# A perceiver layer on one core: eight context row tiles and one unit of each dense block turned from plain float32 products into products of two halves

## The edit

- `early_values`: the first eight of the 16 context row tiles (blocks 0 and 1) are split. GpSimd rounds a row tile (`row_hi`) and subtracts (`row_lo`), four tiles before it computes the first inverse root and four after; the probabilities of those blocks are split too (`p_hi` by ScalarE, `p_lo` by VectorE). TensorE makes three float32r products per tile in place of one float32 product. The halves lie in weight slots 6 to 11 and in the tiles `aT_hi`, `aT_lo`, so the context units use 6 slots only.
- Dense blocks have no whole unit. The `aT_full` copy goes away, `aT_hi` and `aT_lo` take four tiles per block. VectorE makes the low of the last unit of each dense block, and of the second unit as well in the last three blocks; GpSimd makes the other lows.
- Sizes: 5 `raw` rooms for 6, 12 weight slots for 10, 5 whole and 7 split turned slots for 6 and 6, leads of 12, 9 and 8 (and 7 for VectorE's lows) for 14, 10 and 9, 12 units prepared for 16.
- Four small VectorE operations become `tensor_scalar` forms.

```diff
@@ -13,18 +13,19 @@
...
 TB = 4
-RAW_SLOTS = 6
+RAW_SLOTS = 5
 EARLY_SLOTS = 3
-WT_SLOTS = 10
+WT_SLOTS = 12
 TP_BANKS = 3
-WHOLE_SLOTS, TURN_SLOTS = 6, 6
-TURN_LEAD, HIGH_LEAD, LOW_LEAD = 14, 10, 9
+WHOLE_SLOTS, TURN_SLOTS = 5, 7
+TURN_LEAD, HIGH_LEAD, LOW_LEAD, DVE_LOW_LEAD = 12, 9, 8, 7
 REFILL = 12
-PREPARED = 16
+PREPARED = 12
 ATT_SLOTS = 4
...
 WARM_UP, WARM_NORM, WARM_LAST = 7, 6, 9
+CTX_SLOTS, SPLIT_ROWS = 6, 8
 EPS = 1e-5
...
@@ -65,13 +66,20 @@
...
             return 0
+        if kind == "dense":
+            return 0
         return WHOLE_MOST if kind in "kv" and i == 0 else WHOLE_LEAST
...
     whole = [u % TB < whole_units(u // TB) for u in range(NU)]
+
+    dve_low = [BLOCKS[u // TB][0] == "dense" and (u % TB == TB - 1 or u % TB == 1 and u // TB >= NB - 3)
+               for u in range(NU)]
+    n_dve_low = [sum(dve_low[:u]) for u in range(NU)]
     is_ctx = [u < NC for u in range(NU)]
...
     n_low = [n - NC for n in n_split]
+    n_pool_low = [n - d for n, d in zip(n_low, n_dve_low)]
     n_whole = [sum(whole[:u]) for u in range(NU)]
...
@@ -105,9 +113,8 @@
...
         o_sb = sb("o_sb", [P, G * P])
-        aT_full = sb("aT_full", [P, ATT_SLOTS, WHOLE_MOST, P])
-        aT_hi = sb("aT_hi", [P, ATT_SLOTS, TB - WHOLE_LEAST, P], F32R)
-        aT_lo = sb("aT_lo", [P, ATT_SLOTS, TB - WHOLE_LEAST, P], F32R)
+        aT_hi = sb("aT_hi", [P, ATT_SLOTS, TB, P], F32R)
+        aT_lo = sb("aT_lo", [P, ATT_SLOTS, TB, P], F32R)
         warm = sb("warm", [P, BW], BF16)
...
@@ -137,6 +144,21 @@
...
 
+        def wt_slot(n):
+
+            return n % CTX_SLOTS if n < NC else (n - NC) % WT_SLOTS
+
+
+        spare = [t[:].rearrange("p a h t -> p (a h t)") for t in (aT_hi, aT_lo)]
+        row_hi, row_lo = ([w[:, n, :] for n in range(CTX_SLOTS, WT_SLOTS)] + [t[:, n * BW:(n + 1) * BW] for n in range(2)]
+                          for w, t in zip((wt_hi, wt_lo), spare))
+        p_hi, p_lo = ([t[:, n * BW:(n + 1) * BW] for n in (2, 3)] for t in spare)
+        assert len(row_hi) == SPLIT_ROWS and ATT_SLOTS * TB * P >= 4 * BW
+
+        def split_tiles(b):
+
+            return max(0, min(TB, SPLIT_ROWS - TB * b))
+
         def raw_slot(b):
...
@@ -250,7 +276,14 @@
...
             else:
-                eng.wait_ge(turned_lo_ready, n_low[u] + 1)
+                wait_low(eng, u)
+
+        def wait_low(eng, u):
+
+            if dve_low[u]:
+                eng.wait_ge(dve_lo_ready, n_dve_low[u] + 1)
+            else:
+                eng.wait_ge(turned_lo_ready, n_pool_low[u] + 1)
 
...
@@ -263,7 +296,7 @@
...
             elif not whole[u] and n_low[u] >= TURN_SLOTS:
-                eng.wait_ge(turned_lo_ready, n_low[u] - TURN_SLOTS + 1)
+                wait_low(eng, split_units[n_split[u] - TURN_SLOTS])
 
...
@@ -351,15 +384,32 @@
...
                 for u in range(done[0], min(n, NU)):
-                    if not whole[u]:
+                    if not whole[u] and not dve_low[u]:
                         pool.wait_ge(turned_hi_ready, n_low[u] + 1)
-                        nc.gpsimd.tensor_tensor(wt_lo[:, n_split[u] % WT_SLOTS, :],
+                        nc.gpsimd.tensor_tensor(wt_lo[:, wt_slot(n_split[u]), :],
                                                 turned(u),
-                                                wt_hi[:, n_split[u] % WT_SLOTS, :].bitcast(F32),
+                                                wt_hi[:, wt_slot(n_split[u]), :].bitcast(F32),
                                                 ALU.subtract).then_inc(turned_lo_ready, 1)
...
 
+            def split_row(r):
+                b, t = divmod(r, TB)
+                if b == 0:
+                    pool.wait_ge(ctx0_landed[t], 16)
+                else:
+                    pool.wait_ge(raw_landed[b], raw_count(b))
+                nc.gpsimd.tensor_copy(row_hi[r], raw[:, b, t, :]).then_inc(row_hi_ready, 1)
+                pool.wait_ge(row_hi_ready, r + 1)
+                nc.gpsimd.tensor_tensor(row_lo[r], raw[:, b, t, :], row_hi[r].bitcast(F32),
+                                        ALU.subtract).then_inc(row_lo_ready, 1)
+
+
+            pool.wait_ge(norm_ready, 2)
+            for r in range(TB):
+                split_row(r)
             inverse_root(0)
+            for r in range(TB, SPLIT_ROWS):
+                split_row(r)
             lows_to(NC + PREPARED)
...
@@ -454,10 +504,7 @@
...
                     a, dst = i % ATT_SLOTS, dense
-                    if whole[u]:
-                        full = aT_full[:, a, c, :]
-                    else:
-                        hi, lo = aT_hi[:, a, c - whole_units(b), :], aT_lo[:, a, c - whole_units(b), :]
+                    hi, lo = aT_hi[:, a, c, :], aT_lo[:, a, c, :]
                     first, final = first and i == 0, final and i == NQ - 1
...
@@ -494,33 +541,25 @@
...
 
-                w = whole_units(NB - 1)
                 units = [TB * (NB - 1) + t for t in range(TB)]
...
                 def operands(t, s):
-                    at = n_split[units[t]] % WT_SLOTS
-                    return aT_hi[:, a, t - w, :], aT_lo[:, a, t - w, :], wt_hi[:, at, s], wt_lo[:, at, s]
+                    at = wt_slot(n_split[units[t]])
+                    return aT_hi[:, a, t, :], aT_lo[:, a, t, :], wt_hi[:, at, s], wt_lo[:, at, s]
 
...
                         pe.wait_ge(aT_hi_ready, NQ)
-                    for t in range(w, TB):
+                    for t in range(TB):
                         if n == 0:
...
                         hi, _, w_hi, w_lo = operands(t, s)
-                        nc.tensor.matmul(dst[:, s], hi, w_hi, start=(n == 1 and t == w), stop=False)
+                        nc.tensor.matmul(dst[:, s], hi, w_hi, start=(n == 1 and t == 0), stop=False)
                         nc.tensor.matmul(dst[:, s], hi, w_lo, start=False, stop=False)
...
                         pe.wait_ge(aT_ready, NQ)
-                    for t in range(w):
-                        if n == 0:
-                            wait_unit_ready(pe, units[t])
-                        mm = nc.tensor.matmul(dst[:, s], aT_full[:, a, t, :], turned(units[t])[:, s],
-                                              start=False, stop=False)
-                        if n == 1:
-                            mm.then_inc(unit_used, 1)
-                    for t in range(w, TB):
+                    for t in range(TB):
                         _, lo, w_hi, _ = operands(t, s)
...
@@ -534,9 +573,20 @@
...
                 pe.wait_ge(x_pT_copied, b + 1)
-                for t in range(TB):
+                n = split_tiles(b)
+                for t in range(n):
+                    pe.wait_ge(row_lo_ready, TB * b + t + 1)
+                    for half in (row_hi, row_lo):
+                        nc.tensor.matmul(x_early[:], p_hi[b][:, t * P:(t + 1) * P], half[TB * b + t],
+                                         start=(b == 0 and t == 0 and half is row_hi), stop=False)
+                for t in range(n, TB):
                     mm = nc.tensor.matmul(x_early[:], xpT_sb[:, b, t * P:(t + 1) * P], raw[:, b, t, :],
-                                          start=(b == 0 and t == 0), stop=(b == NCTX - 2 and t == TB - 1))
+                                          start=False, stop=(b == NCTX - 2 and t == TB - 1))
+                if n:
+                    pe.wait_ge(x_pT_lo_ready, b + 1)
+                for t in range(n):
+                    mm = nc.tensor.matmul(x_early[:], p_lo[b][:, t * P:(t + 1) * P], row_hi[TB * b + t],
+                                          start=False, stop=False)
                 mm.then_inc(x_pv_done, 1)
...
@@ -689,17 +739,22 @@
...
                     act.wait_ge(unit_transposed, u + 1)
-                    if u >= WT_SLOTS:
-                        act.wait_ge(unit_used, u - WT_SLOTS + 1)
-                    nc.scalar.activation(wt_hi[:, u % WT_SLOTS, :], tp_of[u][:], ACT.Copy).then_inc(hi_ready, 1)
+                    if u >= CTX_SLOTS:
+                        act.wait_ge(unit_used, u - CTX_SLOTS + 1)
+                    nc.scalar.activation(wt_hi[:, wt_slot(u), :], tp_of[u][:], ACT.Copy).then_inc(hi_ready, 1)
                 done[0] = max(done[0], min(n, NC))
...
                         act.wait_ge(unit_turned, n_turned[u] + 1)
-                        act.wait_ge(unit_used, split_units[n_split[u] - WT_SLOTS] + 1)
-                        nc.scalar.activation(wt_hi[:, n_split[u] % WT_SLOTS, :], turned(u),
+                        if n_low[u] >= WT_SLOTS:
+                            act.wait_ge(unit_used, split_units[n_split[u] - WT_SLOTS] + 1)
+                        elif n_low[u] >= CTX_SLOTS:
+                            act.wait_ge(x_pv_done, NCTX - 2)
+                        else:
+                            act.wait_ge(unit_used, NC)
+                        nc.scalar.activation(wt_hi[:, wt_slot(n_split[u]), :], turned(u),
                                              ACT.Copy).then_inc(turned_hi_ready, 1)
...
@@ -721,7 +776,12 @@
...
```

(56 more changed lines are left out.)

## The computation

```python
def _layernorm(x, axis=-1, eps=1e-05):
    m = jnp.mean(x, axis=axis, keepdims=True)
    v = jnp.var(x, axis=axis, keepdims=True)
    return (x - m) / jnp.sqrt(v + eps)
...
# x (1, 128, 512) f32, ctx_4096 (1, 2048, 512) f32, w_qkv (6144, 512) f32, w_dense (512, 4096) f32,
# W_gate, W_up (1792, 512) f16, W_down (512, 1792) f16
def _L0_xattn_ref(query, key):
    a = jnp.einsum('bqd,bkd->bqk', query, key)
    e = jax.nn.softmax(a, axis=-1)
    c = jnp.einsum('bqk,bkd->bqd', e, key)
    return c

def _L0_attn_ref(q, w_qkv, w_dense):       # 32 query heads, 8 key/value heads, head size 128
    qkv = q @ w_qkv.T
    ...
    scores = jnp.einsum('bskgd,btkd->bkgst', qh, kh) * scale
    scores = jnp.where(causal, scores, jnp.finfo(scores.dtype).min)
    probs = jax.nn.softmax(scores, axis=-1)
    attn = jnp.einsum('bkgst,btkd->bskgd', probs, vh)
    attn = attn.reshape(Bq, Sq, NHEADS * HEAD_D)
    return attn @ w_dense.T

def _L0_ffn_ref(x, W_gate, W_up, W_down):
    gate = jnp.einsum('bsh,mh->bsm', x, W_gate)
    up = jnp.einsum('bsh,mh->bsm', x, W_up)
    h = jax.nn.silu(gate) * up
    out = jnp.einsum('bsm,hm->bsh', h, W_down)
    return out

x = x + _L0_xattn_ref(_layernorm(x, axis=-1), ctx_4096)
x = x + _L0_attn_ref(_layernorm(x, axis=-1), L0_attn_w_qkv, L0_attn_w_dense)
x = x + _L0_ffn_ref(_layernorm(x, axis=-1), L0_ffn_W_gate, L0_ffn_W_up, L0_ffn_W_down)
```

## The kernel as it stood

| what | value |
|---|---|
| time, median of 3 runs | 157.5 us (157.27 to 157.59) |
| the profiled execution: its own time, its span | 157.32 us, 155.5 us |
| TensorE matmuls busy, granted clock | 149.6 us (96%), 1.00 |
| VectorE, ScalarE, GpSimd busy | 101.7, 96.2, 75.7 us (65%, 62%, 49%) |
| chain that ended last: TensorE's share | 82% |
| main DMA queue | 30.94 MB, 98.9% |
| GpSimd `wt_lo` subtraction | x58, 1289 ns each |
| VectorE low of a unit (`wt_lo`, context) | x16, 686 ns each |
| feed-forward down weight DMA, issue to landing | 9.6 us |

### One profiled run, no edit

How to read it: one execution, slowest core, us unless ns; L and a number is a source line. 1 busy time by engine, 2 the same in 40 slices (tenths; PEclk the granted TensorE clock), 3 DMA queues, 4 the chain that set the end, 5 groups by cost and what they waited for, 6 DMA issues and landing times.

```text
span 155.5 us, 2513 instructions
## 1 busy us (share of the span) xinstructions
PE 149.6 (96%) x817; PEld 110.2 (71%) x819; DVE 101.7 (65%) x254; ACT 96.2 (62%) x220; POOL 75.7 (49%) x70
## 2 busy tenths in 40 slices
PE   6799999999999999999999999999999998999993
PEld 2598887446656768878786877778697784455992
DVE  0778779798789195797878878887843245114232
ACT  3445559925028785996959869595977111997320
POOL 2010000599618779497796969879697101000000
DMA  5999999999999999999999999999999998000002
GB/s 143 318 393 347 219 227 228 226 227 228 227 228 227 224 228 224 225 227 223 225 226 223 224 227 220 219 223 212 250 237 238 236 261 181 4 0 0 0 2 67
DMA packets 66445, 31.36 MB, mean 202 GB/s; under 512 B 23040, under 2 KB 64256, under 8 KB 66432
## 3 DMA queue, kind: packets, MB, share of 16 engines
q1 hardware_dynamic: 66288, 30.94, 98.9%
q10 hardware_dynamic: 144, 0.26, 0.5%
HBM read 25.43 MB, written 0.26 MB: 165 GB/s over the span
## 4 chain that ended last, share of the span: by engine, by line
PE 82%; issue 7%; DMA 3%; DVE 2%; POOL 2%; ACT 1%; SPq 1%; POOLq 0%; DVEq 0%
PE bank L475 11%; PE bank L490 9%; PE bank L492 9%; PE bank L491 9%; PE bank L648 8%; PE bank L425 8%; PE bank L538 7%; PE bank L590 5%; PE bank L607 4%; PE bank L381 3%; DMA raw<-in_ctx 3%; PE bank L671 2%; PE bank L669 2%; POOL wt_lo L356 2%; PE bank L409 1%
## 5 line engine op out<-in xcount | busy, mean ns | idle before, releaser
L356 POOL TENSOR_TENSOR wt_lo<-turned_split,wt_hi 128x512 fp32r<-128x512 f32 x58 | 72.9, 1289 | 33.9 <-ACT wt_hi L702 33.7
L702 ACT ACTIVATE wt_hi<-turned_split 128x512 fp32r<-128x512 f32 x58 | 34.6, 622 | 4.0 <-PE bank L486 2.8
L831 DVE STREAM_TRANSPOSE turned_split<-raw 128x512 f32<-128x512 f32 x50 | 32.7, 683 | 0.0
L490 PE MATMUL bank<-wt_hi,xT_hi 128*128 128x512 f32 x44 | 22.6, 514 | 0.0
L772 ACT ACTIVATE p_sb<-p_sb,s_negmax 128x128 f32<-128x128 f32 x32 | 12.5, 391 | 8.8 <-DVE s_negmax L951 8.8
L492 PE MATMUL bank<-wt_hi,xT_lo 128*128 128x512 f32 x44 | 17.4, 395 | 0.0
L491 PE MATMUL bank<-wt_lo,xT_hi 128*128 128x512 f32 x44 | 17.2, 392 | 0.0
L694 ACT ACTIVATE wt_hi<-bank 128x512 fp32r<-128x512 f32 x16 | 9.3, 598 | 10.6 <-PE bank L381 6.8
L475 PE MATMUL bank<-turned_whole,xT_full 128*128 128x512 f32 x28 | 14.1, 595 | 0.1
L831 DVE STREAM_TRANSPOSE turned_whole<-raw 128x512 f32<-128x512 f32 x18 | 12.2, 681 | 1.5 <-DMA raw<-in_L_attn_w_dense 1.3
L838 DVE TENSOR_TENSOR wt_lo<-bank,wt_hi 128x512 fp32r<-128x512 f32 x16 | 10.7, 686 | 3.2 <-ACT wt_hi L694 3.2
(11 more groups left out here) (136 smaller groups left out, 294.0 us busy)
## 6 DMA issues: line engine op xcount, KB each, us to landing
raw<-in_L_attn_w_qkv SPq DMA_DIRECT2D x36, 256.0 KB, 6.8
raw<-in_L_attn_w_dense SPq DMA_DIRECT2D x32, 256.0 KB, 6.9
raw<-in_ctx SPq DMA_DIRECT2D x3, 1024.0 KB, 9.8
ffn_wt<-in_L_attn_w_qkv SPq DMA_DIRECT2D x12, 256.0 KB, 6.9
raw<-in_ctx SPq DMA_DIRECT2D x4, 256.0 KB, 4.0
x_sb<-in_x ACTq DMA_DIRECT2D x1, 256.0 KB, 3.7
out<-raw SPq DMA_DIRECT2D x2, 128.0 KB, 1.8
ffn_wt<-in_L_ffn_W_gate SPq DMA_TRANSPOSE x1, 13.2
```

Of the source, the lines that this page charges most:

```text
L356: nc.gpsimd.tensor_tensor(wt_lo[:, n_split[u] % WT_SLOTS, :], turned(u), wt_hi[:, n_split[u] % WT_SLOTS, :].bitcast(F32), ALU.subtract).th ...
L490: nc.tensor.matmul(dst[:], hi, w_hi, start=first, stop=False)
L702: nc.scalar.activation(wt_hi[:, n_split[u] % WT_SLOTS, :], turned(u), ACT.Copy).then_inc(turned_hi_ready, 1)
L831: nc.vector.transpose(turned(u).rearrange("p (j b) -> p j b", b=32), part).then_inc(unit_turned, 1)
```

## Timing with the edit

Run time went up by 2.2%.

The changed kernel takes 161.72 us (median of 6 runs, 160.26 to 161.91) against 157.57 us before (6 runs on the same chip): a ratio of 1.022, 95% interval 1.018 to 1.026. The profiled execution took 161.77 us, its span is 160.0 us.

What follows compares the result with a forecast made beforehand. The prediction took TensorE to bound the kernel from the context stage to the last dense block. Its sum was 157.5 - 2.6 (conversions) + 1.0 (give-back) = 155.9 us; it predicted 155.8 us, range 154.6 to 157.2 us.

Steps and rivals of the forecast that it cites:

- The prices on TensorE: Early values and dense units: each conversion to three float32r products saves 0.16 us, 1.3 us in each part, 2.6 us together.
- The failed step: Pairs of blocks: added work stays off TensorE's path if it keeps up; VectorE gains about 0.6 us, all below 8.8 us.
- ScalarE's extra work: Pairs of blocks: ScalarE gains about 0.6 us per pair and stays below the 8.8 us a pair would take.
- The give-back behind the dense blocks: Before the first silu: down weights land near 131.4 us, ScalarE's conversion moves by 1.0 us only, costing about 1.0 us.
- GpSimd's row work: Context rows: sixteen passes of 1.24 us take about 20 us from about 9.5 us on, ending near 30 us.
- The forecast's way to a slower kernel: Slow GpSimd row passes, late early values and prepared units: TensorE stands 4 us, about 158.9 us; chance of slower 0.11.

## Afterwards

### Why the forecast of 155.8 us was wrong

**The cause of the outcome.** VectorE's subtractions for the dense units (the lows) stand in its order in front of the score reduction, and they read both inputs from SBUF while GpSimd does the same. A low that meets GpSimd takes up to 1.81 us instead of 0.64 us. This delays the reduction by 1.5 us, with it ScalarE's exponentials and its copy of the next q projection (the q copy), and TensorE stands 0.9 us in each of three pairs of blocks and 2.05 us once near the end. A pair of blocks takes 9.90 us instead of the 8.82 us that the work needs. With the low one step later, behind the reduction, the pair took 8.82 us and the kernel 156.7 us; with the low in its place but GpSimd's subtractions cut to 64 columns the pair took 8.80 us and the kernel 156.0 us; the changed kernel took 161.7 us.

**The prices on TensorE were right.** The forecast put a float32 product at 0.86 us and three float32r products at 0.70 us, so 0.16 us for each conversion. With the low out of the way a pair took 8.82 us instead of 8.98 us: just that. Four row tiles took 2.77 us instead of 3.43 us, so eight gave 1.3 us. The first projection started 1.67 us earlier. The rest comes from something that the forecast passed over, and not from the products: from the last part of the values product to the first projection it took 5.67 us (36.00 to 41.67 us) instead of 6.11 us (37.23 to 43.34 us), and with the new sizes alone in the kernel before it took 5.68 us too (38.19 to 43.87 us). VectorE took up that last part 0.09 us after TensorE had done its first third, where it had been 0.51 us before (38.98 to 39.49 us). Why it was late there the rows don't say.

**The failed step.** The forecast said that the added work is off TensorE's path if it keeps up, and tested this by busy sums: VectorE 7.35 us of 8.98 us, about 0.6 us more. There it failed twice, and the loss needed both. First the price: 0.69 us is that of a context low, which reads PSUM and one SBUF tile; the new one reads two SBUF tiles beside GpSimd and took up to 1.8 us in the pairs. Second, a sum of busy time doesn't see order. VectorE was busy 8.80 us of 9.90 us, never full, yet the kernel ran at the pace of a loop through VectorE, ScalarE and TensorE in which the low was one link.

What this loop could bear stands in the rows of the kernel before: ScalarE's q copy ended at 103.54 us and TensorE took it up at 104.59 us, 1.05 us later (timelines of ScalarE and of TensorE).

```profile
102.85 0.69 ACT L757 ACTIVATE qk_sb<-bank,rstd 128x512 f32<-128x512 f32 x1
...
104.59 0.60 PE L425 MATMUL bank<-ident,qk_sb 128*128 128x128 f32 x4
```

With the change's other work in place and the low out of the way 0.41 us of this were left (101.70 to 102.11 us). The low of 1.78 us delays the reduction by 1.46 us, about 1.05 us more than that, and the pair took 1.08 us more than 8.82 us. The low of 0.68 us, beside GpSimd's cut subtractions, delayed it by 0.34 us (88.63 to 88.97 us) and just fitted. So at the price that the forecast had at hand the place would have cost nothing in the pairs.

**ScalarE's extra work was harmless in the pairs, as forecast.** From the first exponential to the start of the q copy it took 3.60 us instead of 3.11 us, which is most of what was lost of the loop's slack, but with the low moved the same 3.59 us (97.44 to 101.03 us) left TensorE without a gap in the pairs.

**The give-back behind the dense blocks did not happen in the changed kernel.** The forecast took 1.0 us back because the down weights would land near 131.4 us, after ScalarE was ready for them. In the changed kernel TensorE was 4.4 us late there, so it could not matter. Whether it would have mattered hangs on the stream, which the forecast had taken as fixed and which varied from run to run. With only the rows split and the new sizes, the last transfer was issued at 119.83 us and not at 121.84 us, and ScalarE's conversion started at 130.67 us without a wait, 1.7 us earlier than before. With VectorE's lows cut to 64 columns it was issued at 122.63 us and took 11.0 us, and ScalarE did wait 0.83 us for it.

**GpSimd's row work was over-priced.** Sixteen passes were put at 20 us, ending near 30 us. The rounding took 0.61 us and not 1.24 us, and all was done at 22.6 us, ahead of its first use in each block. The row splitting harmed nothing: with the rows split, the new sizes and the dense blocks as before the kernel took 155.7 us, 0.981 of before (0.974 to 0.989).

**The forecast's way to a slower kernel was the wrong one.** It named late rows and late prepared units. The new sizes, alone in the kernel before, took 156.9 us, 0.990 of before (0.982 to 0.998), so they cost nothing.

**Part of the loss is the clock's.** TensorE's waits for the q copy in the last five pairs add up to 4.9 us (0.23, 0.88, 0.87, 0.88, 2.05 us). After the gap of 2.05 us the granted clock was 0.50 for a while and six products took 0.43 us instead of 0.23 us. In four of the six executions the mean clock was 0.989 and the span 159.9 to 160.0 us; in the two at 1.000 it was 158.3 us. So the clock costs 1.7 us where it falls. From the first lengthened pair to the last norm 6.1 us were lost; the waits and the clock less the 1.3 us that the dense products save make 5.3 us of them. The rest is, by an estimate, how a wait is counted: from the modelled end of the last product, 0.40 us after its start, while in an unbroken stream the next one starts 0.23 us after it. Five times 0.17 us is 0.85 us. The Trainium skill ("TensorE: Matmul & The Clock Gate", "What's actually happening") names 1.2 and 2.4 GHz as the two levels and idleness of TensorE as what lowers the clock. The trace agrees with the levels (0.23 and 0.43 us for the same product) and shows the lower one behind the gap of 2.05 us.

**What the dense part is worth.** Placed one step later it gained nothing here: the kernel with the dense blocks as before and the one with the low moved have the same span, 153.8 us. In the latter TensorE stood 0.63 us for ScalarE's last q copy. Gaps at this place stand in every run that has VectorE's lows and a readable profile (2.05 us in the changed kernel, 1.57 us with lows of 64 columns, 1.52 us with GpSimd's subtractions cut), and none is listed in the kernel before or with its dense blocks. What makes them, and the rest of the difference, is open.

### What to carry to other kernels

Before giving an engine more work, find the operation that stands behind it in that engine's program order, and who waits for it: a busy sum below 100% says nothing when the engine is a link in a loop through other engines. Measure that loop's slack: how long the result at its end lies ready before it is taken up. Put work without a deadline behind the operation that others wait for; here one step of lead was worth 5 us. And price an operation by one with the same operands and the same neighbours: on VectorE a low with one input in PSUM cost 0.69 us beside GpSimd, the same subtraction with both inputs in SBUF up to 1.8 us.

### What the hardware showed

**A VectorE operation with two SBUF inputs waits for GpSimd's running one.** The low of 512 columns took 0.64 to 0.70 us with GpSimd idle and up to 1.81 us beside it; of 64 columns 0.18 us and 1.34 us. The difference is about one GpSimd subtraction (1.25 us) at most, and hardly depends on the width of the waiting operation. GpSimd pays too: three of its subtractions, one of them around a low at 98.95 us, took 4.21 us instead of 3.75 us.

```profile
97.67 4.21 POOL L389 TENSOR_TENSOR wt_lo<-turned_split,wt_hi 128x512 fp32r<-128x512 f32 x3
```

The Trainium skill ("GPSIMD Engine Reference", "Key points") says that GpSimd shares its SBUF interfaces with VectorE and contends with VectorE instructions that have two SBUF inputs. By that rule, lows and GpSimd's subtractions get in each other's way and transposes from SBUF or operations from PSUM do not. The trace agrees: transposes took 0.68 us on average in the changed kernel and with GpSimd's subtractions cut, and the changed kernel's context lows, with one input in PSUM, took 0.69 us each while GpSimd split the rows (13.0 of 16.0 us busy), as before. That the contention takes the form of waiting for a running operation is read from the lows of 64 columns: the one that began at 97.41 us ended at 98.75 us, and GpSimd's subtraction beside it, the fifth of six in 7.51 us from 92.40 us on, ran from 97.41 to 98.66 us.

**The same wait hides in tiny operations.** In the kernel before, an addition of two 128x1 operands between the values product and the first projection took 0.46 us; GpSimd was in its subtractions until 41.24 us, and the addition ended at 41.25 us. With the new sizes alone GpSimd had finished at 40.94 us and the same operation took 0.16 us (VectorE's timelines of the kernel before, and of the kernel before with the new sizes):

```profile
40.79 0.46 DVE L930 TENSOR_TENSOR row_sum<-x_sum 128x1 f32<-128x1 f32 x1
```

```profile
41.33 0.16 DVE L930 TENSOR_TENSOR row_sum<-x_sum 128x1 f32<-128x1 f32 x1
```

In the changed kernel, in `tensor_scalar` form and with GpSimd idle, it took 0.21 us, so here the form had no share that shows. It gained no time by itself: VectorE then waited 0.26 us for TensorE, and its next step on the values product came 0.86 us after the one before it in both kernels (40.42 to 41.28 us, 38.76 to 39.62 us).

The form does show where GpSimd is busy. In the kernel before, a multiply-add of three 128x1 operands (`scalar_tensor_tensor`) ran from 33.23 to 33.79 us and a product of two (`tensor_tensor`) from 34.02 to 35.02 us. They ended as GpSimd's fourth and fifth subtraction did (28.81 us + 4 x 1.243 us = 33.78 us, and 35.03 us). In the changed kernel the same multiply-add, as `tensor_scalar` with two of its operands as scalars, took 0.27 us in the middle of a subtraction of GpSimd (its second of seven, 30.69 to 31.94 us). Timelines of VectorE, before and after:

```profile
33.23 0.56 DVE L907 SCALAR_TENSOR_TENSOR x_tot<-x_tot,x_shrink,x_sum 128x1 f32<-128x1 f32 x1
...
34.02 1.00 DVE L910 TENSOR_TENSOR x_scale<-x_scale,x_shrink 128x1 f32<-128x1 f32 x1
```

```profile
31.33 0.27 DVE L981 TENSOR_SCALAR x_tot<-x_tot,x_shrink,x_sum 128x1 f32<-128x1 f32 x1
```

In the changed kernel's chain of waits none of these operations stands; in that of the kernel before the addition does.
